# Both offsets of a merge-path step packed into one word, on a graph network kernel

## The diff under test

The two int32 offsets of a step, so far two neighbouring words of the table, are packed into one word: the second is shifted left by 16 and or-ed onto the first. VectorE does this in `plan_steps` for four tables, with eight more operations for each order. The tables in DRAM and SBUF have half as many words. In `pairs`, TensorE's sequencer loads 16 words instead of 32 for 16 steps, and takes each apart by register operations: a shift right by 16 for the second offset, and the word less 65536 times that for the first.

```diff
 def plan_tables(k_, name):
-    steps = {n: k_.dram(f"{name}_{n}", [1, STEPS * 2], I32) for n in ("steps", "spread", "x_steps", "m_steps")}
+    steps = {n: k_.dram(f"{name}_{n}", [1, STEPS], I32) for n in ("steps", "spread", "x_steps", "m_steps")}
...
-        part = k_.sb("part", [1, STEPS], I32)
+        part, packed = k_.sb("part", [1, STEPS], I32), k_.sb("packed", [1, 4, STEPS], I32)
...
-            for to, of in ((plan["steps"], tab), (plan["spread"], spread), (plan["x_steps"], x_tab), (plan["m_steps"], m_tab)):
-                sp.dma_start(to, of[:, :, :].rearrange("o s q -> o (s q)")).then_inc(tables_put, 16)
+            for i, to in enumerate(("steps", "spread", "x_steps", "m_steps")):
+                sp.dma_start(plan[to], packed[:, i, :]).then_inc(tables_put, 16)
...
             mine.settle()
+            both = (tab, spread, x_tab, m_tab)
+            for of in both:
+                mine(v.tensor_scalar(of[0:1, :, 1], of[0:1, :, 1], 16, None, SHL))
+            mine.settle()
+            for i, of in enumerate(both):
+                mine(v.tensor_tensor(packed[:, i, :], of[0:1, :, 0], of[0:1, :, 1], ALU.bitwise_or))
+            mine.settle()
             dve.sem_inc(tables_ready, 1)
...
 def pairs(nc, table, at, first, second):
-    of = words(nc, PE_, table, at * 2, 2 * Q4 * Q4, 0, max(first, second))
-    return [(of[2 * i].with_bounds(min_val=0, max_val=first), of[2 * i + 1].with_bounds(min_val=0, max_val=second)) for i in range(Q4 * Q4)]
+    packed = words(nc, PE_, table, at, Q4 * Q4, 0, (second << 16) + first)
+    return [((w - (w >> 16) * 65536).with_bounds(min_val=0, max_val=first), (w >> 16).with_bounds(min_val=0, max_val=second)) for w in packed]
...
-        spread, gates = k_.sb("spread", [1, STEPS * 2], I32), k_.sb("gates", [1, SG * 2], I32)
+        spread, gates = k_.sb("spread", [1, STEPS], I32), k_.sb("gates", [1, SG * 2], I32)
```

More of the change, by code:

```diff
@@ L1210, in sum_by_source @@
         krel = k_.sb("krel", [P, STEPS])
-        steps, gates = k_.sb("steps", [1, STEPS * 2], I32), k_.sb("gates", [1, SG * 2], I32)
+        steps, gates = k_.sb("steps", [1, STEPS], I32), k_.sb("gates", [1, SG * 2], I32)
         tile_end, node_end = k_.sb("tile_end", [1, SORTED], I32), k_.sb("node_end", [1, TN], I32)
@@ L1532, in gather_features @@
         pay, krel = k_.sb("pay", [P, SORTED], I32), k_.sb("krel", [P, STEPS])
-        spread = k_.sb("spread", [1, STEPS * 2], I32)
+        spread = k_.sb("spread", [1, STEPS], I32)
         iota_i, iota, zeros = k_.sb("iota_i", [P, P], I32), k_.sb("iota", [P, P]), k_.sb("zeros", [P, 512])
@@ L2293, in last_layer @@
         pay, krel = k_.sb("pay", [P, SORTED], I32), k_.sb("krel", [P, STEPS])
-        steps, gates = k_.sb("steps", [1, STEPS * 2], I32), k_.sb("gates", [1, STEPS // Q4 * 2], I32)
+        steps, gates = k_.sb("steps", [1, STEPS], I32), k_.sb("gates", [1, STEPS // Q4 * 2], I32)
         tile_end, group_end = k_.sb("tile_end", [1, SORTED], I32), k_.sb("group_end", [1, GROUPS + 2], I32)
```

## The computation

```python
edge_index = jnp.stack([src, dst])
h = jnp.maximum(_layernorm(x), 0.0)
x = x + L0(h, edge_index, edge_weight, ...)      # q[row]*k[col], softmax over all edges, v[col]*attn summed by row
h = jnp.maximum(_layernorm(x), 0.0)
x = x + L1(h, ..., src, dst)                     # graph attention: el[src] + er[dst], softmax per dst,
                                                 # sum of alpha * feat[src] by dst
h = jnp.maximum(_layernorm(x), 0.0)
x = x + L2(h, edge_index, edge_attr, ...)        # mean of edge_attr by src, then three linear + batchnorm
h = jnp.maximum(_layernorm(x), 0.0)
x = x + L3(h, edge_index, ...)                   # mean of h[dst] by src, then a linear layer
```

## Baseline

| | |
|---|---|
| Median of 3 runs | 4680.24 us (4676.29 to 4683.86) |
| The profiled execution's own time | 4682.59 us |
| Its span in the profile | 4680.2 us |
| Mean granted TensorE clock | 0.797 of full speed |
| TensorE busy (matmul) | 3239.2 us (69%) |
| TensorE busy (weight load) | 2586.0 us (55%) |
| VectorE busy | 2550.2 us (54%) |
| ScalarE busy | 1810.6 us (39%) |
| GpSimd busy | 2698.6 us (58%) |
| DMA | 980.03 MB, mean 209 GB/s |

### Profiler output for the unedited kernel

How to read it: one execution, slowest core, us unless ns; L and a number is a source line. 1 busy time by engine, 2 the same in 40 slices (tenths; PEclk the granted TensorE clock), 3 DMA queues, 4 the chain that set the end, 5 groups by cost and what they waited for, 6 DMA issues and landing times. The chain is left out here.

```text
span 4680.2 us, 69592 instructions
## 1 busy us (share of the span) xinstructions
PE 3239.2 (69%) x15619; PEld 2586.0 (55%) x15620; DVE 2550.2 (54%) x7636; ACT 1810.6 (39%) x4057; POOL 2698.6 (58%) x3428
## 2 busy tenths in 40 slices
PE   0125666666663998777799981777888868766666
PEld 0112333355552887666799981765444356655555
DVE  6965666544444443555455558555776667742222
ACT  0003444354442665444200000434556645544443
POOL 0006777677774333777677761435882067767776
PEclk6557999887766999999755555989999989986666
DMA  8906999988883998788433331876667867764554
GB/s 214 246 18 208 294 292 296 286 273 252 252 254 120 302 300 276 251 258 256 149 105 106 106 92 68 275 247 194 202 202 234 284 206 240 240 210 149 153 150 119
DMA packets 699639, 980.03 MB, mean 209 GB/s; under 512 B 76345, under 2 KB 396559, under 8 KB 697374
## 3 DMA queue, kind: packets, MB, share of 16 engines
q1 hardware_dynamic: 474566, 533.22, 36.7%
q10 hardware_dynamic: 153832, 260.30, 17.3%
q0 software_dynamic: 70976, 183.89, 14.1%
HBM read 541.25 MB, written 435.87 MB: 209 GB/s over the span
## 5 line engine op out<-in xcount | busy, mean ns | idle before, releaser
L1383 POOL TENSOR_SCALAR n_hid<-n_x,n_rs,n_nb 128x128 f32<-128x128 f32 x1176 | 514.2, 454 | 252.6 <-DVE n_nb L1375 252.4
L2342 POOL DMA_INDIRECT l_m<-all_P,l_pay x391 | 390.7, 999 | 124.8 <-issue 92.1
L796 PE MATMUL l_ps<-l_m,l_hot 128*128 x1568 | 332.5, 388 | 177.9 <-DVEq L781 141.9
L1570 POOL DMA_INDIRECT gf_f<-all_feat,gf_pay x392 | 381.0, 972 | 123.5 <-issue 119.2
L937 POOL DMA_INDIRECT n_ea<-all_ea_by_edge,n_idx x392 | 372.9, 951 | 133.4 <-issue 119.1
L1058 POOL DMA_INDIRECT sc_kv<-all_kv,sc_pay x392 | 376.6, 961 | 120.1 <-issue 118.8
L1119 PE MATMUL sc_ps<-sc_q,sc_hot_t 128*128 x1568 | 318.4, 378 | 182.8 <-ACTq L1099 182.8
L959 PE MATMUL n_ps_o<-all_wall,n_hidt 128*128 128x400 f32 (+1 forms) x782 | 334.1, 570 | 157.5 <-DVE n_o L977 157.5
L796 PEld LDWEIGHTS l_ps<-l_m,l_hot 128*128 128x128 f32 x1568 | 296.4, 285 | 214.6 <-issue 214.1
L1119 PEld LDWEIGHTS sc_ps<-sc_q,sc_hot_t 128*128 128x128 f32 x1568 | 289.6, 273 | 212.1 <-issue 207.2
L1622 PEld LDWEIGHTS gf_ps_e<-att_node_er,gf_hot_t 128*128 128x128 f32 x1568 | 356.6, 332 | 0.0
(11 more groups left out here) (386 smaller groups left out, 7157.8 us busy)
## 6 DMA issues: line engine op xcount, KB each, us to landing
all_kv<-n_o SPq DMA_DIRECT2D x130, 396.0 KB, 3.5
all_sums<-bs_y ACTq DMA_DIRECT2D x98, 514.0 KB, 4.0
n_x<-all_x SPq DMA_DIRECT2D x196, 256.0 KB, 3.5
mlp_z<-all_turned SPq DMA_DIRECT2D x108, 256.0 KB, 4.4
all_turned<-mlp_y ACTq DMA_DIRECT2D x108, 256.0 KB, 3.9
sc_q<-all_q SPq DMA_DIRECT2D x98, 272.0 KB, 4.4
all_q<-n_o SPq DMA_DIRECT2D x130, 204.0 KB, 4.2
all_feat<-n_feat SPq DMA_DIRECT2D x98, 264.0 KB, 2.5
```

The lines of the kernel that those rows point to most:

```text
L796: nc.tensor.matmul(ps[:, bass.ds(node, width)], hot[:, h, q, :], flat[:, bass.ds(tile, width)], start=False, stop=True, skip_group_check=T ...
L1383: ins = self.nc.gpsimd.tensor_scalar(out[:, q, :], x[:, q, :], self.rs[:, s, q:q + 1], self.nb[:, s, q:q + 1], ALU.mult, ALU.add)
L1570: pool.indirect_dma_start(f[:, g % SLOTS, q, :], None, t["feat"], bass.IndirectOffsetOnAxis(ap=pay[:, e:e + 1].bitcast(U32), axis=0)).then ...
L2342: pool.indirect_dma_start(m[:, e % RING, :], None, t["P3"], bass.IndirectOffsetOnAxis(ap=pay[:, e:e + 1].bitcast(U32), axis=0)).then_inc(g ...
```

## Measured

Change in run time: +3.7%.

The changed kernel takes 4853.18 us (median of 4 runs, 4846.19 to 4863.45) against 4678.26 us of the kernel before on the same chip: ratio 1.0374, 95% interval 1.0361 to 1.0388. It is 3.7% slower, 175 us. The profiled execution spans 4852.4 us.

The account below looks back on a forecast made before the run. Only `sum_by_target` was held bound by TensorE's queue; gathers or matmuls bound the others. Saving 50 us, less 39 added with 15 hidden (net 26), less 8 for tile waits and 3 for planning, gave minus 15: 4665 us, between 4635 and 4705.

Parts of the forecast that it names:

- What bounds the kernel: Gathers pace `edge_scores`, `gather_features` and `last_layer`, matmuls `sum_by_source` (339.5 of 341 us); a shorter load gains only in `sum_by_target`.
- the forecast of no change: In `edge_scores` and `last_layer` gathers set the pace, so a shorter load hides there.
- The load of 16 words: On TensorE's queue in `sum_by_target`, a load of 16 words takes 1.1 us, at 64 ns a word.
- The saving of 50 us: In `sum_by_target`, 49 iterations save 1.0 us each through the shorter load, 50 us in all.
- The added register work: In `sum_by_target`, a shift, a multiply and a subtraction add about 50 ns a step, 39 us in 784 steps.
- The estimate that 15 us of the added work hide behind the matmuls: In `sum_by_target`, 15 us of added register work hides, an iteration of 6.1 us having 4.3 us of matmuls.
- The strongest way to the other side: Shift recomputed per use, group split, 150 ns more a step: `sum_by_target` iteration grows about 0.5 us, loses 25 us; total 4708.
- The eight table operations: In the planning, they mostly fit beside the gathers and cost 1.5 us for each order, 3 us.

## Afterwards

### Why the prediction was wrong

The forecast was 4665 us, 15 less than before; the changed kernel took 4853.18.

**The main cause.** The change halves TensorE's register loads, but it puts longer register work into each of the 784 steps of a stage, on the same queue that issues the matmuls. A step cost that queue 133 ns before and 350 ns after; 784 times 217 ns is 170 us a stage. In the two stages that sum along the path this made the queue the limit, and they grew by 90 us (`sum_by_source`) and 86.5 us (`sum_by_target`), which is the whole 175 us. In `sum_by_target` the 49 loads became 77 us shorter together (138.0 to 60.6), which leaves 93 of the 170. In `sum_by_source` they became only 17 us shorter (123.6 to 107.0), and some 64 us of the added work fitted beside the matmuls (49 times the 1.3 us worked out below), which leaves 89. With the split left out and the short load kept, the same two stages took 340.0 and 219.5 us (342.0 and 298.4 before the change) and the kernel 4603.9; with the split kept and the loads long again, 474.4 and 446.6 us and 5007.07. The split costs, and the short load saves.

**What bounds the kernel: wrong for one stage, incomplete for another.** The prediction held that in `sum_by_source` a change of the queue's work hides, since the matmuls filled 339.5 of 341 us. True for a shorter load, but the same rows were taken as safety against more work. With 6.97 us of matmuls an iteration, a load of 2.47 us and 16 steps of 133 ns, with about 1.1 us around them, the queue had some 1.3 us to spare. The change added 16 times 0.217, 3.5 us, and took off about 1 at best. I worked this sum for `sum_by_target` alone. `gather_features` was called paced by its gathers, with TensorE's queue behind them; but TensorE's matmuls filled 483 of its 496.0 us, at a granted clock of 0.50, so both shared the limit. With the split and the long load TensorE's products took 545.3 us and outlasted the gathers by 59; with the cheaper split below they took 476.2 us and the gathers outlasted them by 15. That the changed kernel kept its time there (489.6 us) was luck: with the load left long the same split cost that stage 49 us. For the first and the last of the five stages the forecast of no change held (+0.4 and -1.4 us).

**The load of 16 words: right in length, too small in its saving.** Forecast 1.1 us; measured 1.102 at least and 1.122 as the median in `sum_by_target`. The forecast came from a load of 32 words at 2.13 us and one of 8 words at 0.60, and the line through them holds. The saving of 50 us was 49 times the difference of the shortest loads. The loads of that stage had a median of 2.72 us before, not 2.13, and together they saved 77 us. The term was too small, and in the direction that should have helped the forecast.

**The added register work: the step that failed.** Forecast was about 50 ns a step, for a shift, a multiply and a subtraction; it measured 217. Of these, 93 ns are an operation of 32 ns that stands alone behind the group, with its gap, once in every step; 124 ns are the group itself, 55 to 179. I had put 50 ns on three more operations beside one group of 55 ns, with no row that showed a longer group or an operation outside a group. The estimate that 15 us of the added work hide behind the matmuls fell with it, for a queue that needs 7.8 us an iteration against the 4.3 us of matmuls that I had counted hides nothing.

**The strongest way to the other side: right in kind, far too small.** It named a split group and 150 ns more a step, and put 25 us on it, in `sum_by_target` alone; its 4708 us lay just outside the range that the prediction gave. At the real 217 ns that stage lost 86.5 us, and the other one, which the alternative left untouched, lost as much again. Even 150 ns a step is 118 us a stage, 68 after the 50 of the load, and 16 times 150 ns is 2.4 us an iteration where it said 0.5, so the alternative was not priced by its own numbers.

**The eight table operations: right, somewhat too large.** Forecast 3 us for both orders. The eight operations keep VectorE busy for 6.3 us in the first order, but most of that falls into its wait for gathered rows (4.6 us before, none after). From the first operation on the steps of the first order to the last of the second, planning took 84.0 us before and 85.4 after, and 84.9 to 86.1 in four other runs with these eight operations: 1 to 2 us.

**What no step had: a slow load in `sum_by_source`.** There the load of 16 words has a median of 2.28 us where it takes 1.11 in `gather_features`. It lasts longer when ScalarE's queue has issued a store of sums about 1 us before it (by 1.19 us in 36 loads; what in the store does this stays open), and in the slowed loop store and load fall into that order in nearly every iteration. With the stores issued one pair of node tiles later the median was 1.107 us, the stage 384.4 us in place of 432.1, and the kernel 4804.12. So of the 90 us of that stage some 48 are this meeting, and 42 the register work alone; without the register work the load's length would be hidden, as in the kernel before, where it was 2.47 us and cost nothing. Two other explanations failed on the way: with most of the writes into SBUF beside it gone the load stayed at 2.21 us, and with ScalarE's own loads moved elsewhere at 2.05.

**What the split needed to cost.** With the first offset taken as the remainder of the word by 65536, one group of 128 ns does the whole step, with no operation alone behind it. The step takes 207 ns, the two stages 340.0 and 278.8 us, and the kernel 4646.7 us, a ratio of 0.9945 (0.9926 to 0.9965) to the kernel before. The shift by 16 is not the dear part: put into each step of the kernel before, it took the group from 55 to 84 ns and the kernel to 4693.83 us. Which of the others, the subtraction of two registers, the product or their order, makes the remaining 51 ns of difference between the two groups was not separated.

The traces also show how far TensorE's queue was ahead of its matmuls: before the change, 11 matmuls of `sum_by_source` started, as the median, while one register load was under way, so they had been queued ahead of it. After the change it was 3, since a queue that needs 350 ns for a step of 436 ns of matmuls gets ahead by little and spends it all on the load.

### What to carry to other kernels

Price register work on an engine's queue as work of its own: sum a loop iteration's loads, fused groups, lone operations and branches, and compare the sum with the data path's time in every stage where the loop runs, in the stages that now look safe as well. Time the forms of an expression before one goes into an inner loop: here one form of the same split cost 350 ns a step and another 207, and the difference decided the sign. A quantity that keeps step with a loop will be found beside every slow iteration; move it alone before it is called the cause.

### What the runs showed of the hardware

- A load of registers from SBUF by TensorE's queue took at least 1102 ns for 16 words and 2127 for 32, and by VectorE's 593 for 8: about 64 ns a word behind a fixed part of about 80. ScalarE's loads of 8 words in `edge_scores` took 538 ns at least after the change.
- At the line of the step's matmul a fused group on TensorE's queue took, as the median, 46 ns with one word used for both offsets, 55 with the two words of the kernel before, 84 with one shift more, 128 with a shift and a remainder, and 179 with a shift, a product and a subtraction, where an operation stands alone behind it. That operation lasts 32 ns in the profile but takes 93 ns of the queue.
- With a store issued by ScalarE's queue about 1 us before it, a register load of TensorE in `sum_by_source` took longer by 1.19 us for 16 words (36 loads) and by 1.16 for 32 (21 loads). For 16 words moving the store alone took this away (a median of 1107 ns in place of 2276); for 32 it was not tried. I had not expected loads into registers to depend on another queue's stores at all.
